# Four tiles of expert 0 computed among the last groups of attention, in one block

### What does this kernel compute?

```python
h = concat(patches @ W + b + pos_emb, txt)                 # (128, 48, 256)
# linear attention over the 48 tokens, by running sums
Q, K = x @ WQ.T, x @ WK.T                                  # x = layernorm(h)
fwd = Q @ V_b * cumsum(K @ W_b)
inv = cumsum(K @ Winv.T @ V_b) * (Q @ Winv.T @ W_b)
tri = Q @ V_t * cumsum(K @ W_t) * (z @ X_t)                # z = running mean of x
h = h + ((fwd @ U_b.T + alpha_bi * inv @ U_b.T + alpha_tri * tri @ U_t.T + biases) / counts) @ WO.T
# mixture of 8 experts, the best 2 of each token
gate = x @ W_gate                                          # x = layernorm(h)
mask = softmax(where(gate >= kth(gate, 2), gate, -inf))
y = relu(x @ W1[e] + b1[e]) @ W2[e] + b2[e]                # W1: 256 x 1024, W2: 1024 x 256
h = h + mean over e of (y * mask[e])
```

### Which lines change?

Both stages are put into one block. The buffers of the expert stage that had memory of their own are laid over buffers of attention that are dead by then. The ticks are written out (before, four of them were a loop). The first four tiles of expert 0 are computed in ticks 11 to 13, two of the banks of PSUM are renumbered for it, and the list of expert 0 is filled up: behind groups 4, 7, 8 and 9 its end is raised to at least 256, 512, 768 and 1024 rows, and the first 1024 rows of the list are written with padding ahead of all scatters. The results of the three first early tiles are kept in buffers of their own and added to the output behind the last scatter. The weights of expert 0 are split in tick 1, those of expert 1 are loaded during attention, and the pads of the lists are written pair by pair by the sync engine.

```diff
+EARLY = 4
+EARLY_GROUPS = (4, 7, 8, 9)
+CAP = TOKENS + PAD + EARLY * TILE
+SKEW = (EARLY - 1) * TILE
...
+            for t in range(EARLY):
+                sp.dma_start(lists[TILE * t:TILE * t + TILE, :].rearrange("(k p) c -> p k c", p=P),
+                             pad[:]).then_inc(prefilled, 16)
...
+            def early_load(t):
+                scattered_through(sp, EARLY_GROUPS[t])
+                load(t, TILE * t)
...
+            store(0)
+            weights(1, 0)
+            for g in range(1, 9):
+                store(g)
+            sp.wait_ge(tok_done, 8)
+            early_load(0)
+            store(9)
+            store(10)
+            early_load(1)
+            store(11)
+            early_load(2)
+            early_load(3)
+            sp.wait_ge(table_ready, 1)
+            write_pads(0)
+            write_pads(1)
+            sp.wait_ge(tie_done, 1)
             sp.wait_ge(stored, 16 * GROUPS)
+            sp.wait_ge(x2_ready, STEPS)
+            sp.dma_start(b2_s, b2.partition_broadcast(P)).then_inc(b2_in, 16)
+            sp.wait_ge(lists_done, 1)
...
             nc.vector.tensor_scalar(rev0[:], dest1[:], -1.0, float(LIST_ROWS + 1), ALU.mult, ALU.add
                                     ).then_inc(rev0_ready, 1)
+            if g in EARLY_GROUPS:
+                i = EARLY_GROUPS.index(g) + 1
+                dve.wait_ge(carry_step, i)
+                nc.vector.tensor_scalar(carry[:, 0:1], carry[:, 0:1], float(TILE * i + 1), None, ALU.max
+                                        ).then_inc(carry_ready, 1)
...
+            last = GROUPS - 1
+            dve_keys(dve, last)
+            dve_h2(dve, last - 1)
+            dve_low_x(dve, 1)
+            dve_forward(dve, last)
+            dve_stats2(dve, last - 1, 0)
+            dve_choose(dve, last - 2, 1)
+            dve_inverse(dve, last)
+            dve_pair(dve, 0, 0, SUB)
+            dve_route(dve, last - 2, 1)
+            dve_low_factors(dve, last)
+            for q in range(1, HC // 2):
+                dve_pair(dve, 0, q, SUB)
+            dve_h2(dve, last)
+            dve_low_x(dve, 2)
+            dve_stats2(dve, last, 1)
+            dve_choose(dve, last - 1, 0)
+            dve_route(dve, last - 1, 0)
+            for q in range(HC // 2):
+                dve_pair(dve, 1, q, SUB)
+            dve_y_early(dve, 0)
+            dve_low_x(dve, 3)
+            dve_choose(dve, last, 1)
+            dve_route(dve, last, 1)
...
+            for t in range(EARLY - 1):
+                pool.wait_ge(early_ids, t + 1)
+                for s in range(SUB):
+                    pool.wait_ge(y_ready, SUB * t + s + 1)
+                    waited(pool, pool_waited)
+                    add_rows(y_early[t][:, s, :], ids_e[:, t, s:s + 1], s)
+                for s in range(SUB):
+                    pool.wait_ge(added[s], 16 * (t + 1))
+            meta_from_next(EARLY + 1)
+            scatter_ids(EARLY)
+            split_next(1, 1)
...
+            pe_keys1(pe, last)
+            pe_query1(pe, last)
+            pe.wait_ge(xtl_ready, 2 * GROUPS)
+            pe_xe(pe, 1)
+            pe_out(pe, last - 1)
+            pe_t2(pe, last - 2, 1, (0,))
+            pe_query2(pe, last)
+            pe_t2(pe, last - 2, 1, (1,))
+            pe_gate(pe, last - 2)
+            pe_x_ready(pe, 0)
+            pair(0, 0)
+            pair(0, 1)
+            pe_rank(pe, last - 2, 1)
+            pair(0, 2)
+            pair(0, 3)
+            pe_out(pe, last)
+            pe_t2(pe, last - 1, 0, (0,))
+            pe_xe(pe, 2)
+            pe_t2(pe, last - 1, 0, (1,))
+            pe_x_ready(pe, 1)
+            pair(1, 0)
+            pe_gate(pe, last - 1)
+            pair(1, 1)
+            pair(1, 2)
+            pe_rank(pe, last - 1, 0)
+            pair(1, 3)
+            pe.wait_ge(h2_ready, 2 * GROUPS)
+            pe_y_free(pe, 1, SUB)
+            pe_second(pe, 1, 0, SUB, range(0, 4))
+            pe_t2(pe, last, 1, (0,))
+            pe_second(pe, 1, 0, SUB, range(4, 6))
+            pe_t2(pe, last, 1, (1,))
+            pe_second(pe, 1, 0, SUB, range(6, HC))
+            pe_xe(pe, 3)
+            pe_gate(pe, last)
+            pe_x_ready(pe, 2)
+            pair(2, 0)
+            pair(2, 1)
+            pe_rank(pe, last, 1)
+            pair(2, 2)
+            pair(2, 3)
```

More of the change, by code:

```diff
@@ L120, in build @@
[L120 to L131, removed]
+        program(nc, sb, over, sems, common, psum, ps, cst, ident, table, lists, out, out_steps, txt, xp, tok_wt, tok_b, pos,
+                pack_a, pack_qk, pack_b, alphas, w1_v, w2_v, b1t, b2, consts, h_all, w1h, w1l, w2hl, b2_s, raw,
+                w1raw, w2raw, b1_s)
@@ new lines, in pairs_of_experts, with each_expert, expert @@
+        def pairs_of_experts(eng, body):
+            with eng.Fori(0, E // 2 - 1) as i:
+                for k in range(2):
+                    body(2 * i + k, k, True, True)
+            for k in range(2):
+                body(E - 2 + k, k, k == 0, False)
+        def each_expert(eng, first, second, behind_all):
+            def expert(e, k, another, another_pair):
+                t0 = tile_of(eng, e)
+                t1 = tile_of(eng, e + 1, 1)
+                full = full_of(eng, e)
+                with eng.If(full > t0 + 1):
+                    with eng.Fori(t0 + 1, full) as t:
+                        first(t, e, k, SUB)
+                        second(t, e, k, SUB)
+                with eng.If(t1 > full):
+                    first(full, e, k, 1)
+                    second(full, e, k, SUB)
+                if another:
+                    first(t1, e + 1, 1 - k, SUB)
+                with eng.If(t1 > full):
+                    second(t1, e, k, 1)
+                with eng.If(full + 1 > t1):
+                    second(t1, e, k, SUB)
+                if another_pair:
+                    behind_all(e, k)
+            pairs_of_experts(eng, expert)
@@ new lines, in load, with weights @@
+            def load(t, row):
+                sp.wait_ge(transposed, t + 1)
+                sp.wait_ge(meta_next, t + 1)
+                sp.dma_start(xe, lists[ds(row, TILE), :].rearrange("(s p) c -> p s c", p=P)).then_inc(xe_in, 16)
+            def early_load(t):
+                scattered_through(sp, EARLY_GROUPS[t])
+                load(t, TILE * t)
+            def weights(n, e1):
+                sp.wait_ge(w_low, 2 * e1 + 2)
+                sp.dma_start(w1raw, w1_v[ds(n, 1)].squeeze(0)).then_inc(w_raw, 16)
+                sp.dma_start(w2raw, w2_v[ds(n, 1)].squeeze(0)).then_inc(w_raw, 16)
@@ new lines, in sync_program, with expert @@
+            store(11)
[5 more added lines that the diff above has]
+            sp.wait_ge(tie_done, 1)
+            sp.wait_ge(stored, 16 * GROUPS)
+            sp.wait_ge(x2_ready, STEPS)
+            sp.dma_start(b2_s, b2.partition_broadcast(P)).then_inc(b2_in, 16)
+            sp.wait_ge(lists_done, 1)
+            def expert(e, k, another, another_pair):
+                t0 = tile_of(sp, e)
+                t1 = tile_of(sp, e + 1, 1)
+                sp.wait_ge(pads_in, 16 * (e + 2) if another else 16 * (e + 1))
+                waited(sp, sp_waited)
+                with sp.If(t1 > t0 + 1):
+                    with sp.Fori(t0 + 1, t1) as t:
+                        load(t, nc.s_assert_within(
+                            e * CAP + SKEW + (t - t0) * TILE, 0, LIST_ROWS - TILE,
+                            skip_runtime_bounds_check_because="an expert has at most CAP // TILE tiles"))
+                if another_pair:
+                    weights(e + 2, e + 1)
+                if another:
+                    load(t1, (e + 1) * CAP + SKEW)
+                if another_pair:
+                    write_pads(e + 2)
@@ L286, in _ @@
+            pairs_of_experts(sp, expert)
+            total = tile_of(sp, E)
+            sp.wait_ge(transposed, total + 1)
+            sp.wait_ge(meta_next, total + 1)
+            sp.dma_start(xe, lists[0:TILE, :].rearrange("(s p) c -> p s c", p=P)).then_inc(xe_in, 16)
+            sp.wait_ge(xe_in, 16 * total + 16)
+            sp.wait_ge(w_raw, 32 * E)
+            sp.wait_ge(b2_in, 16)
+            sp.wait_ge(b2_first_in, 16)
             sp.wait_ge(zero_out, 16)
+            waited(sp, sp_waited)
@@ L361, in tick @@
             def tick(g, par):
-                if not isinstance(g, int) or 3 <= g:
+                if g == 3:
+                    pool.wait_ge(prefilled, 16 * EARLY)
+                if 3 <= g:
                     pool_scatter(pool, g - 3, 1 - par)
-                if not isinstance(g, int) or 1 <= g <= GROUPS:
+                if 1 <= g <= GROUPS:
                     pool_ln2(pool, g - 1, 1 - par)
-                if isinstance(g, int) and g < IMG_GROUPS:
+                if g < IMG_GROUPS:
                     for i in ln1_in_tick[g]:
                         pool_ln1(pool, i)
[L370 to L375, removed]
+            for g in range(GROUPS + 3):
                 tick(g, g % 2)
```

(145 more changed lines are left out.)

727 lines of the change are left out of this document (353 added, 374 removed).

### Where does the old version spend its time?

One profiled execution on the slowest core, in us unless ns is written; L12 is line 12 of the kernel. 1 busy time (PEld: TensorE's weight loads), 2 busy tenths in 40 slices (PEclk: granted clock), 3 DMA queues, 4 the chain that ended last, 5 costly groups with the idle time before them and its releaser, 6 DMA issues. The chain is left out here.

```text
span 893.5 us, 19863 instructions
## 1 busy us (share of the span) xinstructions
PE 830.5 (93%) x5484; PEld 748.5 (84%) x5485; DVE 564.9 (63%) x1330; ACT 383.7 (43%) x929; POOL 386.0 (43%) x464
## 2 busy tenths in 40 slices
PE   8999999998507999999999999999999999999995
PEld 6777877776407999999999999999999999999994
DVE  0774888877325655855775585567557757755553
ACT  0234777664214435343533454353435344344431
POOL 1231477777742233633543354336235334533333
PEclk9999999998557999999999999999999999999998
DMA  8612232332363253343325213522533533222222
GB/s 329 258 50 83 91 130 101 135 121 105 116 183 142 36 142 49 49 111 79 48 48 142 47 25 55 140 46 45 136 53 48 118 72 49 48 45 41 43 46 32
DMA packets 52343, 81.19 MB, mean 91 GB/s; under 512 B 5360, under 2 KB 43472, under 8 KB 51920
## 3 DMA queue, kind: packets, MB, share of 16 engines
q1 hardware_dynamic: 31264, 52.87, 17.9%
q0 software_dynamic: 19584, 26.67, 17.9%
q10 hardware_dynamic: 1456, 1.19, 0.5%
HBM read 45.33 MB, written 35.38 MB: 90 GB/s over the span
## 5 line engine op out<-in xcount | busy, mean ns | idle before, releaser
L1366 PE MATMUL bank<-w2hl,hh 128*128 128x512 f32 x800 | 284.7, 398 | 3.7 <-DVE y L1303 3.5
L1191 POOL DMA_INDIRECT out<-y,meta_i x104 | 168.3, 1618 | 262.6 <-DVE y L1310 240.5
L1351 PE MATMUL bank<-xh,w1h 128*128 128x256 f32 (+1 forms) x832 | 235.8, 283 | 6.4 <-issue 4.8
L1351 PE MATMUL bank<-xl,w1h 128*128 128x256 f32 (+1 forms) x832 | 236.8, 285 | 0.0
L1351 PE MATMUL bank<-xh,w1l 128*128 128x256 f32 (+1 forms) x832 | 236.2, 284 | 0.0
L1242 ACT ACTIVATE hid<-bank,b_s 128x256 f32<-128x256 f32 (+1 forms) x416 | 170.7, 463 | 139.4 <-PE bank L1351 129.4
L1368 PE MATMUL bank<-w2hl,hl 128*128 128x256 f32 x800 | 223.8, 280 | 0.0
L1366 PEld LDWEIGHTS bank<-w2hl,hh 128*128 128x128 f32 x800 | 150.4, 188 | 36.7 <-issue 2.8
L1351 PEld LDWEIGHTS bank<-xh,w1h 128*128 128x128 f32 x832 | 159.9, 192 | 10.1 <-issue 8.2
L1274 DVE TENSOR_TENSOR xl<-bank,xh 128x512 fp32r<-128x512 f32 x53 | 36.6, 691 | 196.7 <-ACT xh L1223 196.2
L1351 PEld LDWEIGHTS bank<-xh,w1l 128*128 128x128 f32 x832 | 158.8, 191 | 0.0
(11 more groups left out here) (151 smaller groups left out, 1036.6 us busy)
## 6 DMA issues: line engine op xcount, KB each, us to landing
raw<-in_w SPq DMA_DIRECT2D x16, 1024.0 KB, 7.1
xe<-expert_lists SPq DMA_DIRECT2D x53, 265.0 KB, 2.8
out<-h_all SPq DMA_DIRECT2D x12, 512.0 KB, 2.6
h_all<-in_txt SPq DMA_DIRECT2D x2, 2048.0 KB, 17.7
px<-in_xp SPq DMA_DIRECT2D x5, 768.0 KB, 11.5
out<-y,meta_i POOLq DMA_INDIRECT x104, 3.8
raw<-in_xp SPq DMA_DIRECT2D x2, 768.0 KB, 13.6
expert_lists<-rows,dest POOLq DMA_INDIRECT x96, 2.7
```

Source lines behind the costliest of these rows:

```text
L1191: nc.gpsimd.indirect_dma_start(out=out, out_offset=bass.IndirectOffsetOnAxis(ap=meta_i[:, s:s + 1], axis=0), in_=y[:, s, :], in_offset=Non ...
L1351: last = nc.tensor.matmul(bank_s[c // 2][:, TILE * (c % 2):TILE * (c % 2) + n], w[:, d, P * c:P * c + P], x[:, d, 0:n], start=(d == 0 and ...
L1366: nc.tensor.matmul(bank_y[s][:], hh[:, c, P * s:P * s + P], w2hl[k][:, c, :], start=(c == 0), stop=False)
```

### How fast was the old version?

| | |
|---|---|
| time, median of 3 | 893.46 us |
| profiled execution, span | 893.5 us |
| TensorE busy | 830.5 us (93%) |
| VectorE busy | 564.9 us (63%) |
| ScalarE busy | 383.7 us (43%) |
| GpSimd busy | 386.0 us (43%) |
| mean granted TensorE clock | 0.959 |
| tile loads (xe<-expert_lists) | 53 |

### What was expected?

The prediction took the kernel to be bound by a handover where the change acts, with at most 52.9 us to win. It expected 33 us, less 4 and 2, so 27 us: 866 us, range 852 to 880.

### What happened to the run time?

Run time went down by 3.2%.

The changed kernel takes 864.5 us (median of 4 runs, 864.47 to 865.24), the kernel before 893.6 us (892.71 to 894.22): a ratio of 0.9677, 95% interval 0.966 to 0.9694, 29.1 us less. The profiled execution has a span of 861.3 us and a time of 864.47 us; that of the kernel before has 893.5 and 895.49. The spans differ by 32.2 us.

What follows compares the result with a forecast made beforehand.

Steps and rivals of the forecast that it cites:

- The bound and the tiles: Handover, 210 to 290 us: at most 52.9 us can be won; four tiles, 47 us of TensorE, go there, 33 us expected.
- TensorE's wait of 23.8 us for the first load of the lists: Handover: idle time behind the last scatters, the counts, the pads and the border between the blocks.
- both engines would fit: 210 to 290 us: the other 2.6 tiles need 30 us of TensorE and some 19 us of VectorE beside its 34.8 us.
- the fixed orders: Handover: each engine takes its work in a fixed order and the tiles delay routing; about 60% of the bound expected.
- Written-out ticks: nothing: Ticks of attention: writing them out instead of looping four was given no gain or cost.
- The split of expert 0's weights in tick 1: Tick 1, where TensorE was said to have no slack: a cost of 2 us.
- GpSimd's lag: Behind the last scatter: adds of three early tiles, 21 us of lag, plus expert 1's split; can hold next tiles' y, about 4 us.
- The strongest way to the other side: Expert 0's list short at its marks: up to two filler tiles, 23 us, VectorE's order 12 us more: 895 us; slower 0.04.

### Why was the prediction right?

**The cause.** The gain comes from early tiles computed on TensorE between the last groups of attention, while it would wait for VectorE, ScalarE and the scatters. With everything else of the change in place and only the four tiles put behind the routing, the kernel took 885.9 us in the order of the steady loop and 890.6 us in the order of the change, against 864.5 us: against these two orders the interleaving is worth 21.4 to 26.1 us. With the steady order, 19.2 us of the difference were there at the transposes of the fifth tile already: from 210 to 250 us TensorE did 119 matmuls at a granted clock of 0.53, and in the changed kernel 269 at 0.91. Some of the 21.4 us is a cost of that order and not of the missing overlap, as the pads behind the table of the lists were written 23 us later and TensorE waited 10.5 us for loads instead of 5.1. The interleaving rests on the list that is filled up to whole tiles, which lets a tile be loaded before the last scatter: with those loads put behind the last scatter as well, the kernel took 901.7 and 908.2 us, another 15.8 and 17.6 us. What remains of the change then (one block, ticks written out, weights split earlier, and the bookkeeping of the early tiles) is 8 us slower than the kernel before at 893.5 us. Its first tiles were 8.2 to 11.1 us ahead in the trace, so a kernel without the early tiles and their bookkeeping might gain something; it was not run. The steps are 893.5, + 8.2, - 15.8, - 21.4 = 864.5 us.

**The bound and the tiles.** The prediction read from the stretch 210 to 290 us of the kernel before, where TensorE worked 39.8 of 80 us at a granted clock of 0.50 to 0.74, that at most 52.9 us could be won, and expected about 60% of it, 33 us (62%). Up to the transposes of the fifth tile the changed kernel won 42.1 us. 4.9 us of these were there already when tick 10 began; the other 37.2 us, won between tick 10 and the fifth tile and so in a stretch a little longer than that of the bound, are 70% of it. Both parts of the bound were taken: in the 80 us there are 70.2 us of work, and at a clock of 0.91. It was right that both engines would fit and that the fixed orders would leave gaps; the share was a guess, and a little low. TensorE's wait of 23.8 us for the first load of the lists was put down to the scatters, counts, pads and border together. Of it 14.2 us passed until GpSimd had issued the last scatter and 6.8 us from there to the load's issue; with a load that waited for the last scatter alone, those 6.8 us were 1.7. So only a load that doesn't wait for all scatters could save most of it.

**"Written-out ticks: nothing" was wrong by up to 4.8 us.** With the ticks written out alone in the kernel before, tick 10 began at 189.9 us instead of 194.7 us. In the kernel before, waits of TensorE of 0.98 us at 152 us, 0.69 us at 165 us and 0.28 us at 173 us stood ahead of a fall of its clock. With the ticks written out the same three waits are 0.25, 0.20 and 0.21 us, and the clock is 1.00 from 152 to 194 us. The looped kernel was traced once, in an execution 1.9 us above its median, so the 4.8 us are not known to better than that. The kernel before, by stretch:

```profile
168.00:172.00 4.00, 4.00 (x33) 3.43 (x31) 2.85 (x7) 3.29 (x10) 3.09 (x4) 1.00 0.51 198
172.00:176.00 4.00, 3.72 (x21) 3.20 (x21) 3.73 (x16) 2.82 (x9) 3.09 (x4) 0.81 0.35 119
176.00:180.00 4.00, 4.00 (x14) 3.32 (x13) 3.08 (x17) 1.76 (x5) 3.49 (x5) 0.50 0.24 86
180.00:184.00 4.00, 4.00 (x18) 2.73 (x17) 2.15 (x5) 3.09 (x8) 2.39 (x5) 0.84 0.09 34
```

TensorE is busy nearly all the time and does 14 matmuls in 4 us instead of 21 to 33. A stretch with hardly any idle time was read as one with nothing to win. The kernel with nothing but its ticks written out still took 899.6 us: of a lead of 6.2 us it lost 7.4 us again at two changes of experts, where VectorE's first cast of a tile fell beside GpSimd's split, and 1.2 us more in small steps.

**The split of expert 0's weights in tick 1: 2 us expected, nothing measured.** The output matmuls of tick 2 begin at 100.87 us with it and at 100.92 us without.

**GpSimd's lag: 4 us expected, 8 us given back, and by another way.** GpSimd can add the rows of the three first early tiles only behind the last scatter. The size of this lag was right: the early adds run from 266.6 to 286.0 us, 19.5 us where 21 were expected. The prediction feared that VectorE's next results would wait for them. They did not: from 255 to 320 us VectorE's waits are for ScalarE and TensorE. What the adds did delay is GpSimd's split of expert 1; behind that the sync engine loads the raw weights of expert 2 and only then the seventh tile, and TensorE waited 4.7 us for it. Most of the rest (1.3 us at tile 6, 1.7 at tile 8) is not traced to a cause. The wait of 4.7 us is no clean price either: with the split put ahead of the adds it fell to 1.3 us, but a wait for VectorE grew from 3.7 to 8.8 us, because GpSimd's split then held up a VectorE cast (4.74 us instead of 0.42), and the time was 864.3 us, unchanged. About 2 us more went in the last tile, where 34.0 us of lead became 32.2 us of span: after a wait for VectorE of 2.50 us instead of 2.22, the same 70 matmuls took 13.46 us instead of 11.97 at a granted clock of 0.84 instead of 0.88. In the run with the split first they took 11.86 us. What decides this was not tested.

**The strongest way to the other side** was a list too short at its marks, with filler tiles. It did not happen: both kernels do 832 matmuls of each kind in the first layer. Its price of 895 us was the 33 us of gain against 23 + 12 us of loss; the 4 and 2 us of the prediction's own sum were left out there, and with them it is 901 us.

**The sum.** 33 - 4 - 2 = 27 us forecast, 866 us. Measured in the trace: 42.1 - 8.1 - 1.8 = 32.2 us of span, and 29.1 us of time, 864.5 us; of the 3.1 us between them, 1.9 are that the traced execution of the kernel before was slower than its median, and 1.2 are time outside the span. The number is near partly by luck, because errors cancelled: about 9 us too little won, 2 us of cost that did not exist, and 6 us too little given back.

**What the experiments' expectations got wrong** is also worth having. That moving the tiles behind routing would end at 872 us was reasoned from where the first tile starts. The lead at the first tile was right within 4 us (29 expected, 25.3 measured), but a start 25 us sooner became 4.8 or 11.9 us at the eighth tile. In these runs the early start was worth only what the stages behind it (table, next loads, the next expert's weights) could keep up with.

### What carries over to other kernels?

Where a producer stage ends in a chain between engines and the consumer waits for all of it, look for whole units of the consumer that are complete earlier, and pad to make them so; but place them among the last steps of the chain, as here the kernel with the loads forward and the tiles behind the chain was at most 7.6 us faster than the kernel before, against 29.1 us. Judge such a change at three marks: where the consumer starts, after as many units as were moved, and where the lead stops changing; a lead at the first mark alone is no time won. After any shift, look where the heavy instructions of two engines that hinder each other now meet.

### What did the runs show of the hardware?

A VectorE cast of 128x512 elements takes 0.42 us, but 4.40 to 4.87 us when GpSimd's subtract of 128x2048 elements (4.58 us and more) runs beside it. In the kernel before, a VectorE subtract that takes 2.29 us elsewhere took 6.67 us beside the same GpSimd subtract, and in the changed kernel one of 128x512 elements took 4.97 us instead of 0.69. VectorE's instruction does not slow in proportion; it is held until GpSimd's has ended and then runs: the casts shown above end 0.3 us behind it, the subtract of 2.29 us ends 2.15 us behind it. In the run with the split first, GpSimd's subtract was the one held: it began with a VectorE subtract of 2.29 us and took 6.64 us. The Trainium skill, "SBUF — State Buffer", section "SBUF: two separate sides", says that the port pair which VectorE and GpSimd share is an exclusive lock held for a whole instruction, for VectorE instructions in a 2-port mode or with two inputs in SBUF; all of these rows agree, though no run shows in which mode the cast works. What was not expected is that the same collision costs TensorE next to nothing or nearly 4 us, by which of the four casts of a tile it falls on.

Waits of 0.3 to 1.0 us of a TensorE that was otherwise busy stood ahead of a fall of its granted clock to 0.50 for some microseconds, at 176 us of the kernel before. Whether these waits alone caused it was not tested; the written-out ticks, with waits of 0.20 to 0.25 us at the same places, show no fall.
